# GpSimd writes the values' rows with their bias, and TensorE turns them two tiles later

### What does this kernel compute?

```python
for wr, br, wqkv, we, be in layers:            # three layers
    cols = unfold(t)                           # 288 x 4096 for each image
    cols_n = layernorm_cols(cols, ln_g, ln_b)
    xr = einsum('bdn,ed->ben', cols_n, wr) + br
    q, k, v = split(xr.T @ wqkv.T, 3)          # 8 heads of 18, 4 spans of 1024 tokens
    attn = softmax(einsum('bhsnd,bhsmd->bhsnm', q, k) * SCALE)
    o = einsum('bhsnm,bhsmd->bhsnd', attn, v)
    t = fold(einsum('ben,fe->bfn', o @ heads, we) + be + cols)
```

### Which lines change?

The two additions of the bias to the values' rows go from ScalarE (tiles 24 and 26) to GpSimd, after the third group's lower parts and ahead of the sums. They have a semaphore of their own, `v_split`. TensorE turns the rows after tiles 29 and 30 in place of 27 and 28, and ScalarE copies them after tiles 30 and 31 in place of 28 and 29. In the chunks projected alone, GpSimd writes the rows after its sums.

```diff
@@ load_weights
-                sp.wait_ge(act_split, START + 5 * g)
+                sp.wait_ge(act_split, START + 3 * g)
+                sp.wait_ge(v_split, START + 2 * g)
@@ turn_v, and TensorE's step
-                pe.wait_ge(act_split, START + 5 * g + 5)
+                pe.wait_ge(v_split, START + 2 * g + 2)
...
-                            if q in (27, 28):
-                                turn_v(g, q - 27)
+                            if q in (29, 30):
+                                turn_v(g, q - 29)
@@ ScalarE
-            def value_rows(g, t):
-                act.wait_ge(qn_ready, START + 4 * g + t + 1)
-                act.wait_ge(vt_ready, START + 2 * g)
-                rows = VA if t == 2 else MT
-                act.activation(vrow[0:rows, t - 2, :], qn[0:rows, t, :], ACT.Identity,
-                               bias=cq[0:rows, t:t + 1]).then_inc(act_split, 1)
...
-                        if t >= 2:
-                            value_rows(g, t)
...
-                            if q in (24, 26):
-                                value_rows(g, 2 + (q - 24) // 2)
-                            if q in (28, 29):
-                                take_v(g, q - 28)
+                            if q in (30, 31):
+                                take_v(g, q - 30)
@@ VectorE, scale
-                dve.wait_ge(act_split, START + 5 * (g - 1) + reads[t])
+                if t < 3:
+                    dve.wait_ge(act_split, START + 3 * (g - 1) + t + 1)
+                if t > 1:
+                    dve.wait_ge(v_split, START + 2 * (g - 1) + t - 1)
@@ VectorE, residue
-                dve.wait_ge(act_split, START + 5 * g + t + 1)
+                dve.wait_ge(act_split, START + 3 * g + t + 1)
@@ GpSimd
+            def value_rows(g, t):
+                pool.wait_ge(qn_ready, START + 4 * g + t + 1)
+                pool.wait_ge(vt_ready, START + 2 * g)
+                pool.nop(nofuse=True)
+                rows = VA if t == 2 else MT
+                pool.tensor_scalar(vrow[0:rows, t - 2, :], qn[0:rows, t, :], cq[0:rows, t:t + 1], None,
+                                   ALU.add).then_inc(v_split, 1)
@@ GpSimd, chunks projected alone
                     sums(g + 1, 1 - par, r + par)
+                    value_rows(g, 2)
+                    value_rows(g, 3)
```

More of the change, by code:

```diff
@@ L236, in preact_block @@
         act_split = csem("act_split")
+        v_split = csem("v_split")
         r_ready = csem("r_ready")
@@ L1135, in inverse_std @@
                 op.then_inc(pre_step, 1)
-            reads = (1, 2, 4, 5)
             def scale(g, t):
```

### Where does the old version spend its time?

The page is one execution under the profiler, slowest core; times in us unless marked ns, Lnnn a source line. Parts: engine busy times, 40 slices in busy tenths (PEclk is TensorE's granted clock), DMA queues, the critical chain, the costliest instruction groups (busy, mean ns, idle before and its releaser), DMA issues.

```text
span 7861.5 us, 186335 instructions
## 1 busy us (share of the span) xinstructions
PE 7443.4 (95%) x52148; PEld 3119.1 (40%) x52148; DVE 5000.5 (64%) x9805; ACT 3981.1 (51%) x7374; POOL 1525.1 (19%) x1509
## 2 busy tenths in 40 slices
PE   3899989999999999999999999999999998499999
PEld 1334434444444444444444444444444333133333
DVE  3577767777777777777777777777777775022222
ACT  0156656666666666666666666666666666000000
POOL 0212222222222222222222222222222100200000
PEclk9899999999999999999999999999999999599999
DMA  3212222222223232222222222222222121211100
GB/s 71 62 55 62 60 69 74 72 77 68 80 64 81 67 79 69 79 70 79 68 80 68 79 69 79 70 79 69 80 68 80 54 59 46 61 23 31 31 18 4
DMA packets 493064, 502.51 MB, mean 64 GB/s; under 512 B 248064, under 2 KB 374640, under 8 KB 491972
## 3 DMA queue, kind: packets, MB, share of 16 engines
q1 hardware_dynamic: 492340, 492.67, 23.6%
HBM read 351.86 MB, written 138.27 MB: 62 GB/s over the span
## 4 chain that ended last, share of the span: by engine, by line
PE 91%; issue 2%; DVE 2%; ACT 1%; DMA 1%; SPq 1%; POOL 1%; ACTq 0%; DVEq 0%; POOLq 0%
PE wsum L758 19%; PE two L739 19%; PE score L747 18%; PE aux L697 13%; PE score L902 8%; PE aux L724 5%; PE aux L672 2%; PE two L888 1%; PE two L911 1%; PE aux L682 1%; PE aux L709 1%; PE aux L708 1%; DVE mxs L1155 1%; ACT Pt L964 1%; PE wsum L895 1%
## 5 line engine op out<-in xcount | busy, mean ns | idle before, releaser
L1155 DVE TENSOR_REDUCE mxs<-two 128x1 f32<-128x512 f32 x6144 | 4048.2, 684 | 1668.8 <-PE two L739 1651.2
L964 ACT ACTIVATE Pt<-score 128x512 f32<-128x512 f32 x6144 | 3481.7, 598 | 2344.2 <-PE score L747 2315.4
L747 PE MATMUL score<-Q,K 111*128 111x512 bf16 x6144 | 2350.2, 383 | 49.2 <-ACT Pt L964 24.1
L739 PE MATMUL two<-K,Q 108*128 108x512 bf16 x6144 | 2358.1, 384 | 36.9 <-DVE mxs L1155 15.4
L758 PE MATMUL wsum<-Pt,Vh 128*32 128x256 f32 x24576 | 1651.2, 386 | 4.2 <-issue 4.1
L697 PE MATMUL aux<-T3c,wc 96*108 96x512 f32 x2304 | 1196.6, 607 | 19.9 <-DVE qn L1143 14.8
L739 PEld LDWEIGHTS two<-K,Q 108*128 108x128 bf16 x6144 | 618.1, 101 | 1278.9 <-DVE mxs L1155 592.6
L747 PEld LDWEIGHTS score<-Q,K 111*128 111x128 bf16 x6144 | 598.1, 98 | 1166.8 <-ACT Pt L964 956.2
L758 PEld LDWEIGHTS wsum<-Pt,Vh 128*32 128x32 f32 x24576 | 642.9, 109 | 808.3 <-issue 436.3
L1324 POOL COPY Vh<-Vall 128x144 f32 (+1 forms) x384 | 118.0, 307 | 3222.5 <-PE wsum L758 3221.3
L902 PE MATMUL score<-Vall,w2s 96*128 x1536 | 674.9, 596 | 0.0
(11 more groups left out here) (125 smaller groups left out, 3362.3 us busy)
## 6 DMA issues: line engine op xcount, KB each, us to landing
qkp<-parts SPq DMA_DIRECT2D x192, 324.0 KB
wc<-wc_all SPq DMA_DIRECT2D x87, 486.0 KB
Q<-qkp SPq DMA_DIRECT2D x384, 108.0 KB
K<-qkp SPq DMA_DIRECT2D x384, 108.0 KB
OPc<-o_pad SPq DMA_DIRECT2D x48, 742.5 KB
Rb<-rden_pad SPq DMA_DIRECT2D x192, 185.6 KB
o_pad<-On SPq DMA_DIRECT2D x1536, 20.6 KB
Q<-qkp SPq DMA_DIRECT2D x384, 72.0 KB
```

The lines of the kernel that those rows point to most:

```text
L739: mm(p1_bank(k, par, alone), Q6[0:PROD, par, tile], K6[0:PROD, par, s * SPAN + i * BANK:s * SPAN + (i + 1) * BANK], start=True, stop=True) ...
L747: mm(score[i][:, :], K6[:, par, tile], Q6[:, par, s * SPAN + i * BANK:s * SPAN + (i + 1) * BANK], start=True, stop=True).then_inc(p2_ready, 1)
L964: act.activation(Pt[:, kt % 4, i * BANK:(i + 1) * BANK], score[i][:, :], ACT.Exp, scale=SCALE).then_inc(exp_done, 1)
L1155: dve.tensor_reduce(mxs[:, s // 2, i, (s % 2) * 8 + q:(s % 2) * 8 + q + 1], p1_bank(2 * (8 * s + q) + i, par, alone), AX_X, ALU.max).then_ ...
```

### What were the times without the change?

| what | value |
|---|---|
| median of 3 runs | 7865.99 us (7860.22 to 7875.96) |
| the profiled execution | 7863.49 us, its span 7861.5 us |
| TensorE busy (matmuls) | 7443.4 us, 95% |
| VectorE busy | 5000.5 us, 64% |
| ScalarE busy | 3981.1 us, 51% |
| GpSimd busy | 1525.1 us, 19% |
| chain that ended last | TensorE 91% |
| score matmuls idle for exponentials | 24.1 us, 103 times |
| granted TensorE clock, mean | 0.975 |

### What was expected?

The prediction took TensorE to set the pace in the steps. From 7866 us it took off 22 us for the later copy and added 6.5 us for the chunks projected alone, giving 7850 us, range 7812 to 7884 us.

### What happened to the run time?

The edit hardly moved the run time (+0.27%).

The changed kernel takes 7889.46 us (median of 8 runs, 7876.02 to 7894.68) against 7865.07 us before (8 runs): ratio 1.0027, 95% interval 1.0017 to 1.0036. It is 24 us slower; 7850 us, faster by 16 us, had been forecast, with 7884 us as the upper bound.

What follows compares the result with a forecast made beforehand.

Steps and rivals of the forecast that it cites:

- The two additions taken from ScalarE are worth almost nothing in the steps: In the steps: taking two additions of about 0.72 us each from ScalarE, 124 us over 86 steps, gains almost nothing.
- Copying the turned values later gains 0.25 us in each of 86 steps, 22 us: At each step's end, later turns cover the first copy, recovering half to all of a 0.34 us loss: 22 us gained.
- GpSimd has room in the steps: In the steps: GpSimd's additions, 1.35 to 1.4 us each, finish writing the rows ahead of the turn.
- The named way to the other side: In the steps: GpSimd's addition takes twice the estimate, TensorE waits about 0.6 us in each of 86, 50 us, about 7920.
- The chunks alone lose 0.65 us each, 6.5 us: In the ten chunks projected alone: last addition on the path, 1.35 to 1.4 us instead of 0.72, 6.5 us lost.

### Why was the prediction wrong?

**The main cause.** GpSimd's addition takes far longer than ScalarE's where TensorE has nothing else to do. In the ten chunks projected alone before the first step, TensorE stands still until the last addition of a chunk is there: 1.90 us on GpSimd against 0.72 us on ScalarE. The first score matmul comes at 443.6 us instead of 427.7. With GpSimd's additions in those chunks as the only change, the kernel took 7876.36 us, 10.7 us more than the kernel before (7865.68 us beside it); put on top of the later turns alone, they raised 7858.60 to 7873.86 us, by 15.3 us. With ScalarE's additions put back in those chunks of the changed kernel, the first score matmul came at 426.7 us and the kernel took 7858.18 us, 31 us less than the changed kernel and no slower than the kernel before: more than the chunks' share, because the delays told next went with it.

**The second cause, about as large.** Another 13 to 16 us (7887.04 and 7889.46 us for the changed kernel, against 7873.86 us with the same chunks and turns but ScalarE writing the rows in the steps) go with three one-time delays in which an engine issued late: GpSimd in the twelfth step, ScalarE twice in the last ten steps. TensorE waited 2.79, 3.76 and 5.83 us, and the clock granted to it fell to 0.50 within or right after each wait. Steps 11 and 12 took 171.4 us instead of 165.3, the last ten steps 563.1 instead of 552.4. A second profile of the same program showed them in the same instructions (ScalarE late by 3.16 and 5.69 us instead of 3.77 and 5.84). With only the chunks alone changed back, TensorE waited at most 1.85 us for an engine that issued late; with GpSimd writing the rows in the chunks and ScalarE in the steps, at most 1.38 us. So neither use of GpSimd brings the long waits by itself; they come with the instructions of this one program. In all three cases an 8 KB transfer of instructions begins 1.5 to 2.5 us before the late engine goes on. The same sign stands before every late issue of 1.5 us or more by GpSimd, ScalarE or VectorE in the steps of all eight traces, 32 of 32, though each trace has only some 240 such transfers there, one in 26 us. That fits waiting for code to be loaded; that it is the cause was not tested, nor why it falls where TensorE waits in this program and not in the others.

Against these two losses of some 15 us each stands a gain of about 7 us from the later turns (7858.60 us with them alone, against 7865.68), at the edge of what the spread of the executions lets one tell. Together that is the 24 us.

Point by point:

- *The two additions taken from ScalarE are worth almost nothing in the steps.* Right. With the later turns and ScalarE still writing the rows, the kernel took 7858.60 us; with GpSimd writing them, 7858.18 us.
- *Copying the turned values later gains 0.25 us in each of 86 steps, 22 us.* Wrong, and the first step that failed. The wait behind the second copy did vanish from the last two tiles, 0.55 us. But 0.24 us came out in tile 28, which had been free of it only because the turn stood there and gave ScalarE time; and 0.25 to 0.27 us came back at the next step's start, behind the moved copy. The sum is 0.02 to 0.03 us a step, 2 to 3 us in all by the traces; by the times of whole executions the three kernels with the later turns and the last addition of the chunks on ScalarE (7858.18 to 7859.68 us) were 6 to 7.5 us faster than the kernel before, a third of what was forecast. I had counted what the turns would cover in their new tiles and not what they had covered in their old ones.
- *GpSimd has room in the steps.* Right. Two additions take 3.10 us, end 0.85 us ahead of the turn, and TensorE waited for them in one step of 86, the twelfth. The named way to the other side, an addition of twice the estimate with a wait in every step, did not come; the time went to the other side in another way.
- *The chunks alone lose 0.65 us each, 6.5 us.* Right in kind, too small, and the second step that failed: 15.9 us in the profile. The addition had been sized at 1.35 to 1.4 us from an instruction that ran elsewhere; it takes 1.55 us by itself and 1.90 us here, beside VectorE's casts. It also begins 0.19 us after its input, where ScalarE began after 0.03. From input to turn that is 2.22 us instead of 0.88 (0.19 + 1.90 + 0.13 against 0.03 + 0.72 + 0.13), 13.4 us over ten chunks. The rest goes with the clock: in the first eight chunks it was at its lower level for 64.5 us instead of 49.9, and from the first turn to the end of the second copy it took 3.0 to 3.1 us instead of 2.3 to 2.8; what the clock alone is worth there was not measured. With only the last addition of each chunk back on ScalarE, the first score matmul came at 432.1 us and the kernel took 7859.68 us, so it is the last addition that counts most.
- Of the Trainium skill, "SBUF — State Buffer", section "Who interferes with whom", bears on the longer addition: it says that VectorE's casts can take a port that GpSimd needs, and that the second to start is blocked until the first is done. The trace agrees that the two hold each other up: VectorE's cast takes 0.73 us beside GpSimd's addition and 0.43 us beside nothing, GpSimd's addition 1.90 us beside the casts and 1.55 us in the steps. It shows no full block, at least not of this cast: one that began at 192.06, inside an addition from 191.50 to 193.40, was done at 192.79.
- *The late issues* were in no term, and they carried the time out of the range. The range reached up to 7884 us, and the kernel took 7889.46; with the same chunks and turns but without the three long waits it took 7873.86 us, inside.

### What carries over to other kernels?

A helper engine has room where the pacing engine is busy, and none where that engine waits for it: look for every place where the moved operation runs, the fill of the pipeline above all, and price the slower engine there by its latency, with what runs beside it. When covering work is moved, count the wait that it covered in its old place as well as the one that it will cover in the new. And when a change costs more than its stages explain, compare the traces for engines that are late without a releaser: such delays can belong to one program's instructions, and their places and lengths change with the next edit.

### What did the runs show of the hardware?

- GpSimd's addition of a bias takes as long for 36 rows as for 108, 1552 to 1561 ns over 172 of them in the steps, and more than twice GpSimd's own cast of 108x512 to bf16 in the same steps (613 ns).
- GpSimd and VectorE lengthen each other in the chunks alone: 1.55 to 1.90 us and 0.43 to 0.73 us. VectorE's subtraction right behind the cast kept its 0.69 us.
- Every kernel here has late issues without a releaser. Each of the 32 of 1.5 us or more by GpSimd, ScalarE or VectorE in the steps of the eight traces has an 8 KB transfer of instructions that begins 1.47 to 2.44 us before the engine goes on.
- A one-time wait of TensorE costs more than its length: 2.79 us in the twelfth step was followed by a stretch of 6.8 us at a granted clock of 0.50, and the step took 69.25 us, where such steps take 62.14 (median).
